# A two-layer attention and feed-forward kernel: loads of the first projection regrouped, feed-forward weights rounded in place during the first attention, its rows normalised in two buffers

**Profile.** How to read it: one execution, slowest core, us unless ns; L and a number is a source line. 1 busy time by engine, 2 the same in 40 slices (tenths; PEclk the granted TensorE clock), 3 DMA queues, 4 the chain that set the end, 5 groups by cost and what they waited for, 6 DMA issues and landing times.

```text
span 2637.2 us, 75795 instructions
## 1 busy us (share of the span) xinstructions
PE 1960.7 (74%) x28615; PEld 1516.9 (58%) x28615; DVE 1709.9 (65%) x3927; ACT 1325.6 (50%) x3412; POOL 853.1 (32%) x652
## 2 busy tenths in 40 slices
PE   0365889888898923965856758887875848899995
PEld 0233778777787812422345435555553747799984
DVE  3955778767776857768677548998986542233344
ACT  0264656555565611367552439999995322233331
POOL 0800445444444514035520001111110318533367
PEclk9687999999999965988988979999998669999998
DMA  5133222212222260000000452222232424344455
GB/s 148 49 116 108 52 52 43 52 37 53 51 47 44 47 188 32 0 0 0 0 0 20 151 139 33 36 33 47 32 48 58 124 53 118 79 92 91 92 106 151
DMA packets 383203, 173.00 MB, mean 66 GB/s; under 512 B 218060, under 2 KB 378342, under 8 KB 382694
## 3 DMA queue, kind: packets, MB, share of 16 engines
q1 hardware_dynamic: 376806, 152.39, 25.4%
q0 software_dynamic: 6144, 16.79, 2.2%
HBM read 87.56 MB, written 62.42 MB: 57 GB/s over the span
## 4 chain that ended last, share of the span: by engine, by line
PE 41%; issue 15%; DVE 15%; POOL 11%; ACT 10%; SPq 3%; DMA 3%; DVEq 1%; POOLq 1%; ACTq 0%
PE psum L1971 6%; PE psum L749 6%; PE psum L733 5%; ACT weights L1151 4%; PE psum L761 3%; PE psum L1983 3%; PE psum L1417 2%; PE psum L1361 2%; PE psum L791 2%; POOL xs_dr L1865 2%; PE psum L256 2%; POOL job_yg L1874 2%; DVE masked_scores L1192 2%; POOL ff_a L1335 2%; POOL xh L1882 2%
## 5 line engine op out<-in xcount | busy, mean ns | idle before, releaser
L685 POOL TENSOR_TENSOR weights<-weights,recip 128x1024 f32<-128x1024 f32 x128 | 242.5, 1895 | 365.6 <-DVE recip L873 365.6
L837 ACT ACTIVATE weights_t<-psum 128x512 f16<-128x512 f32 x256 | 139.6, 595 | 277.5 <-PE psum L761 277.3
L1151 ACT ACTIVATE weights<-masked_scores,negmax 128x256 f32<-128x256 f32 x512 | 254.2, 507 | 22.9 <-DVE negmax L1198 22.9
L867 DVE TENSOR_REDUCE negmax<-psum 128x4 f32<-128x1024 f32 x128 | 156.7, 1224 | 137.3 <-PE psum L749 137.2
L827 ACT ACTIVATE weights<-psum,negmax 128x256 f32<-128x256 f32 x512 | 236.1, 487 | 7.7 <-DVE negmax L867 7.7
L1082 PE MATMUL psum<-ident,weights 128*128 128x128 f32 x1024 | 158.7, 289 | 56.6 <-DVE weights_t L1210 55.3
L733 PE MATMUL psum<-k_pairs,q_blocks 96*32 96x256 f16 x4096 | 152.0, 290 | 56.4 <-issue 43.7
L1192 DVE CUSTOM_DVE_ANT_0 masked_scores<-psum,mask_kept 128x256 f32<-128x256 f32 x512 | 185.3, 418 | 11.6 <-PE psum L1072 10.9
L1971 PE MATMUL psum<-job_xt,xwg 128*128 128x256 f16 (+1 forms) x1278 | 177.2, 276 | 17.8 <-DMA job_xt<-x_parts 10.0
L1361 PE MATMUL psum<-xq_t,wu_t 128*128 x576 | 143.0, 407 | 62.9 <-DVE amax_new L1617 46.4
L1882 POOL TENSOR_TENSOR xh<-xh,xh 128x512 f16<-128x512 f32 (+1 forms) x142 | 128.4, 914 | 189.2 <-ACT xh L2028 188.0
(11 more groups left out here) (293 smaller groups left out, 4458.8 us busy)
## 6 DMA issues: line engine op xcount, KB each, us to landing
xs_dr<-zeros SPq DMA_DIRECT2D x6, 1664.0 KB, 14.4
y_dr<-job_y SPq DMA_DIRECT2D x39, 256.0 KB, 2.5
cin<-in_ctx SPq DMA_DIRECT2D x18, 512.0 KB, 3.9
v_b<-v_dr SPq DMA_DIRECT2D x36, 256.0 KB, 3.1
q_dr<-q_part SPq DMA_DIRECT2D x64, 128.0 KB, 1.9
v_dr<-vo SPq DMA_DIRECT2D x16, 512.0 KB, 2.8
k_dr<-k_part SPq DMA_DIRECT2D x64, 128.0 KB, 1.9
q_blocks<-q_dr SPq DMA_DIRECT2D x108, 64.0 KB, 2.7
```

The lines of the kernel that those rows point to most:

```text
L685: nc.gpsimd.tensor_tensor(t["w"][n % NW][:, :, :], t["w"][n % NW][:, :, :], t["recip"][:, n % 2, :].unsqueeze(2).broadcast_to((P, GC, S)), ...
L1151: ins = nc.scalar.activation(t["w"][n % NW][:, g, :], src, ACT.Exp, bias=t["negmax"][:, n % 2, g:g + 1], accum_out=t["sums"][bb][:, g, col ...
```

**Timings so far.**

| what | value |
|---|---|
| median of three runs | 2641.33 us |
| profiled execution, its own time / its span | 2639.05 us / 2637.2 us |
| busy over the span: TensorE, VectorE, ScalarE, GpSimd | 74%, 65%, 50%, 32% |
| mean granted clock of TensorE | 0.897 |
| windows of the trace: 0 to 60 us (loads, tables) | VectorE busy 20.53 us, GpSimd 1.93 us, granted clock 1.00 |
| 60 to 124 us (first two blocks of projection 0) | TensorE 18.64, VectorE 61.14, GpSimd 58.58 us, clock 0.69 |
| 262 to 974 us (attention 0, loads after it) | TensorE 616.09, VectorE 509.46, GpSimd 306.16 us, clock 0.93 |
| 974 to 1030 us (feed-forward, up to its scale) | TensorE 7.88, VectorE 51.27, GpSimd 31.63 us, clock 0.50 |
| 32 loads of the `pos_k` tables (L499) | issued by SyncE from 39.99 us on, for 20.49 us |
| blocks 3 to 8 of projection 0 | one each 17.1 us (K matmuls at 153.49, 170.58, 187.66) |
| second sequence's loads of attention 0 (L620 to L627) | issued from 264.93 to 278.41 us |
| rounding of the feed-forward weights on GpSimd, four passes of 128x4608 | 7.95, 7.86, 7.87, 7.95 us |
| scaling of a round's weights on GpSimd (L685) | 1.895 us each, 128 times |

**Reference program.**

```python
x = x + xattn0(layernorm(x), ctx, ctx, Wq, bq, Wk, bk, Wv, bv, pos_k, pos_v, W_fc, b_fc)
x = x + ffn0(layernorm(x), w_gate, w_up, w_down)
x = x + xattn1(ctx, ctx, layernorm(x), mask, Wv, Wk, Wq, Wout)
x = x + moe(layernorm(x), ...)

def xattn0(...):
    scores = (q @ k.T + einsum('bnqd,qkd->bnqk', q, pos_k[dist])) / sqrt(16)   # dist clipped to -64..64
    w = softmax(scores)
    heads = w @ v + einsum('bnqk,qkd->bnqd', w, pos_v[dist])
    return hidden(heads) @ W_fc + b_fc

def lpbq_dequant(w):                     # w_gate, w_up: 768x256; w_down: 256x768
    wb = w.reshape(O, I // 32, 32)
    s = max(max(abs(wb), axis=-1) / 7, 1e-12)
    return clip(round(wb / s), -8, 7) * s

def ffn0(x, w_gate, w_up, w_down):
    x = act_qdq(x)                       # scale = max(abs(x)) over the whole of x / 32767
    up, gate = act_qdq(x @ dq(w_up).T), act_qdq(x @ dq(w_gate).T)
    gate = act_qdq(gate * fixed_qdq_u16(sigmoid(gate)))
    return act_qdq(gate * up) @ dq(w_down).T
```

**Patch.**

- x is loaded in four pieces with a semaphore each; only the first goes out ahead of the projection's weights. The weights Wq, Wk, Wv come rearranged by the host so that one transfer each loads them. The 19 small loads and those of `pos_k` and `pos_v` are issued by ScalarE.
- The `pos_v` table is split into f16 parts at its 129 rows on VectorE, and the parts are spread through DRAM; the passes on GpSimd are gone. SyncE issues the table's stores and loads after the first block of the projection, no longer ahead of it.
- The feed-forward weights are loaded at the start of attention 0. VectorE takes their block scales in its rounds 2 to 4, and GpSimd rounds them in place in 12 pieces of 128x1536, four in the first iteration's rounds and eight in the last rounds. VectorE takes the statistics of x (L138) as attention 0 completes each sequence.
- The feed-forward stage transposes its weights first, then normalises its rows in two buffers. Two loads per attention whose data nobody used, at its end, are gone.

```diff
+            def small_loads(act, t):
+                for i, v in enumerate((bq_ap, bk_ap)):
+                    act.dma_start(t["bqk"][:, i, :], v.rearrange("(t h) d -> (h d) t", t=2),
+                                  allow_slow_non_contiguous=True).then_inc(b_loaded, 16)
+                act.dma_start(t["bv"][:, :], bv_ap.rearrange("h d -> (h d)").partition_broadcast(P)
+                              ).then_inc(b_loaded, 16)
+                for half in range(2):
+                    for h in range(H // 2):
+                        act.dma_start(t["pk_ends"][h * DH:(h + 1) * DH, half:half + 1],
+                                      pk_ap[2 * K * half, :].unsqueeze(1)).then_inc(b_loaded, 16)
...
+                        sp.dma_start(t["w_raw"][:, i, :, :], w.rearrange("(t p) n -> p t n", p=P)).then_inc(w_loaded, 16)
...
@@ -234,7 +248,10 @@
                                          t["ks"][i][:, hh, :].rearrange("p (b s) -> p b s", b=2)
                                          ).then_inc(k_stored, 16)
 
-                with sp.Fori(0, NS - 1, 1) as s:
+                step(0)
+                if later is not None:
+                    later()
...
+            def first(act, t):
+                pk, pv = a["L0_xattn_pos_k"], a["L0_xattn_pos_v"]
+                for half in range(2):
+                    act.dma_start(t["pv_ends"][:, half, :], pv[2 * K * half, :].partition_broadcast(P)
+                                  ).then_inc(consts_loaded, 16)
+                act.dma_start(t["pv"][0][:, :], pv[0:2 * K, :]).then_inc(pv_loaded, 16)
+                act.dma_start(t["pv"][1][0:1, :], pv[2 * K:2 * K + 1, :]).then_inc(pv_loaded, 16)
+                act.dma_start(t["pk"][:, :], pk[0:2 * K, :]).then_inc(pk_loaded, 16)
+                act.dma_start(t["pk_last"][0:1, :], pk[2 * K:2 * K + 1, :]).then_inc(pk_loaded, 16)
...
+                sp.wait_ge(pv_step, 6)
+                for part in (HI, LO):
+                    rows, last = (t["pvp"][i][part] for i in range(2))
+                    by_half = extv_dr[part].rearrange("h m d -> m h d")
+                    sp.dma_start(by_half[lo:lo + 2 * K], rows[:, :, :]).then_inc(ext_written, 16)
+                    sp.dma_start(by_half[hi:hi + 1], last[0:1, :, :]).then_inc(ext_written, 16)
+                    for half in range(2):
+                        sp.dma_start(extv_dr[part][half:half + 1, 0:lo, :],
+                                     rows[0:1, half, :].unsqueeze(1).broadcast_to((1, lo, DH))).then_inc(ext_written, 16)
+                        sp.dma_start(extv_dr[part][half:half + 1, hi + 1:2 * S, :],
+                                     last[0:1, half, :].unsqueeze(1).broadcast_to((1, 2 * S - hi - 1, DH))
+                                     ).then_inc(ext_written, 16)
...
+                sp.wait_ge(ext_written, 16 * 12)
+                for kt in range(2):
+                    for part in (HI, LO):
+                        rows = bass.AP(extv_dr[part].tensor, (kt * 2 * S + kt * P + used[kt].start) * DH,
+                                       [[DH, P], [1, n_used * DH]])
+                        sp.dma_start(t["vw"][part][:, kt, :], rows).then_inc(tables_loaded, 16)
...
+                dve.wait_ge(pv_loaded, 32)
+                dve.wait_ge(consts_loaded, 32)
+                for i, n in enumerate((2 * K, 1)):
+                    nc.vector.tensor_tensor(t["pvr"][i][0:n, :, :], t["pv"][i][0:n, :].unsqueeze(1).broadcast_to((n, 2, DH)),
+                                            t["pv_ends"][0:n, :, :], ALU.subtract).then_inc(pv_step, 1)
+                dve.wait_ge(pv_step, 2)
+                for i in range(2):
+                    nc.vector.tensor_scalar(t["pvp"][i][HI][:, :, :], t["pvr"][i][:, :, :], W_UP, None, ALU.mult
+                                            ).then_inc(pv_step, 1)
+                dve.wait_ge(pv_step, 4)
+                for i in range(2):
+                    nc.vector.scalar_tensor_tensor(t["pvp"][i][LO][:, :, :], t["pvr"][i][:, :, :], W_UP,
+                                                   t["pvp"][i][HI][:, :, :], ALU.mult, ALU.subtract).then_inc(pv_step, 1)
...
@@ -568,11 +594,15 @@
 
                 for n in range(LAG):
                     round_(0, n)
+                    if begin is not None:
+                        begin(n)
                 with eng.Fori(0, NIT - 1, 1) as it:
                     for n in range(LAG, LAG + NB2):
                         round_(it, n)
                 for n in range(LAG, LAG + NB2):
                     round_(NIT - 1, n)
+                    if end is not None:
+                        end(n - LAG)
...
+                load_more(sp)
                 for bb in range(2):
                     sp.sem_inc(r_loaded[bb], 16)
...
+                def sequences(it, last):
                     for bb in range(2):
-                        sp.wait_ge(s_ps, it * NB2 + NC * (bb + 1) + 2)
-                        sp.wait_ge(v_padded, it * 2 + bb + 1)
-                        load(sp, t, (it * 2 + bb + 2) % B, bb)
+                        if not last:
+                            sp.wait_ge(s_ps, it * NB2 + NC * (bb + 1) + 2)
+                            sp.wait_ge(v_padded, it * 2 + bb + 1)
+                            load(sp, t, it * 2 + bb + 2, bb)
...
-                rounds(pool, [(1, scale), (2, low_v), (6, sum_heads), (7, low_heads)])
+                rounds(pool, [(1, scale), (2, low_v), (6, sum_heads), (7, low_heads)], begin=lambda n: n >= 4 and round_blocks(pool, 0, n - 4),
+                       end=lambda n: 2 <= n < 10 and round_blocks(pool, 1 + (n - 2) // 4, (n - 2) % 4))
...
@@ -914,8 +949,14 @@
                         ins = nc.vector.scalar_tensor_tensor(xs, psum[:, 7, m * D:(m + 1) * D], 1.0 / W_UP, xs,
                                                              ALU.mult, ALU.add)
                     ins.then_inc(fc_added, 1)
-
-                rounds(dve, [(8, add), (1, reciprocals), (0, maxima), (2, evacuate), (3, heads)])
+                    dve.wait_ge(fc_added, it * 2 + n // NC + 2)
+                    for m in range(2):
+                        i = (it * 2 + n // NC) * 2 + m
+                        ins = nc.vector.bn_stats(stats[:, i, :], x_sb[:, i, :])
+                    ins.then_inc(x_stats, 1)
+
+                rounds(dve, [(8, add), (1, reciprocals), (0, maxima), (2, evacuate), (3, heads)], 
+                       begin=lambda n: 2 <= n < 5 and block_steps(dve, n - 2))
...
-                with sp.Fori(0, B // 2, 1) as it:
+                with sp.Fori(0, B // 2 - 1, 1) as it:
                     for bb in range(2):
                         sp.wait_ge(x_out, it * NB2 + NC * (bb + 1) + 1)
-                        load((it * 2 + bb + 2) % B, bb)
-                for bb in range(2):
-                    sp.wait_ge(in_loaded[bb], 16 * in_dmas * (B // 2 + 1))
+                        load(it * 2 + bb + 2, bb)
...
+            t = {"raw": sb("fw_raw", [P, 3, n], stack=stack), "magic": sb("magic", [P, 1], stack=stack)}
...
+            def sync(sp):
+                for i, nm in enumerate(("L0_ffn_w_gate", "L0_ffn_w_up", "L0_ffn_w_down")):
+                    w = a[nm]
+                    sp.dma_start(t["raw"][:, i, :].rearrange("p (t n) -> p t n", n=w.shape[1]),
+                                 w.rearrange("(t p) n -> p t n", p=P)).then_inc(w_loaded, 16)
...
+            def block_steps(dve, i):
+                if i == 0:
+                    dve.wait_ge(w_loaded, 48)
+                nc.vector.tensor_reduce(t["wam"][:, i, :], blocks(i), X, ALU.max, apply_absolute_value=True
+                                        ).then_inc(w_amax, 1)
+                dve.wait_ge(w_amax, i + 1)
+                nc.vector.tensor_scalar(t["wsc"][:, i, :], t["wam"][:, i, :], 1.0 / W_QMAX, TINY, ALU.mult, ALU.max
+                                        ).then_inc(w_step_done, 1)
+                dve.wait_ge(w_step_done, i + 1)
+                nc.vector.reciprocal(t["wam"][:, i, :], t["wsc"][:, i, :]).then_inc(w_recip, 1)
+
+            def round_blocks(pool, i, step):
+                wam, wsc = (t[n_][:, i, :].unsqueeze(2).broadcast_to((P, n // QBLOCK, QBLOCK)) for n_ in ("wam", "wsc"))
+                magic = t["magic"][:, :].broadcast_to((P, n))
+                flat = t["raw"][:, i, :]
+                if step == 0:
+                    if i == 0:
+                        pool.wait_ge(magic_set, 1)
+                    pool.wait_ge(w_recip, i + 1)
+                    nc.gpsimd.tensor_tensor(blocks(i), blocks(i), wam, ALU.mult).then_inc(w_round, 1)
+                elif step == 1:
+                    pool.wait_ge(w_round, 3 * i + 1)
+                    nc.gpsimd.tensor_tensor(flat, flat, magic, ALU.add).then_inc(w_round, 1)
+                elif step == 2:
+                    pool.wait_ge(w_round, 3 * i + 2)
+                    nc.gpsimd.tensor_tensor(flat, flat, magic, ALU.subtract).then_inc(w_round, 1)
+                else:
```

(156 more changed lines are left out.)

122 lines of the change are left out of this document (34 added, 88 removed).

**Effect.** The edit saved 2.4% of the run time.

The changed kernel takes 2581.93 us (median of four runs, 2579.05 to 2585.06); the kernel before, run beside it, 2643.12 us. The ratio is 0.976, with a 95% interval of 0.9746 to 0.9774. That is faster, but by some 60 us, not the forecast 89, and outside the stated range of 2526 to 2574 us.

A forecast was written before the change was run, and what follows sets the result against it. Neither end bound by arithmetic: VectorE held up by GpSimd, attention 0 bound by TensorE. Projection 0's net 45 us less, attention 0's 18 more and 3 less, attention 1's 4 and feed-forward's 55 less sum to 89: 2551 us, range 2526 to 2574.

The forecast's parts named there:

- The feed-forward stage, forecast 55 us less: Feed-forward stage: the 100.5 us up to the first matmul shrink to about 45 us, 55 us less.
- The forecast's parts of what remains: Feed-forward stage before its first matmul: weights' transposes and splits 18 us, eight blocks at 2.8, scale and first quantisation 4.
- The standing still in projection 0: Projection 0: VectorE's normalisations are held up by GpSimd; without its pos_v passes some 43 us of standing still go.
- The earlier start: Projection 0: VectorE's statistics can start perhaps 20 us earlier.
- as had been feared: Start of projection 0: GpSimd's clears now run there and may hold back some of the 20 us gain.
- The step that failed: Projection 0: SyncE issues the tables' transfers between blocks of 17.1 us, about 18 us lost.
- Attention 0, forecast 15 us more: Attention 0, bound by TensorE: 10 us more waiting for weights, 8 us more moved work, 3 us less at its end.
- The wait for the weights: Attention 0, round 2: VectorE waits for weights whose loads are issued only after 278 us, about 10 us more.
- 8 us more for scales, statistics and rounding: Attention 0: rounding pieces, block scales and statistics mostly fit into idle time, leaving 8 us more.
- 3 less at the end: End of attention 0: its last loads no longer stand ahead of the last stores, 3 us less.
- Attention 1 and the rest: Attention 1: perhaps 4 us less, as last loads no longer stand ahead of the last stores.
- The rival: Standing still has another cause and stays, moved work lies fully on the path: about 2700 us; slower given 0.02.

**Why the prediction was right on the direction and wrong on the size.**

The main cause of the measured outcome is the feed-forward stage: the time from its start to its first gate matmul fell from 100.5 to 45.2 us, which is 55.4 of the 56.9 us between the two profiled executions. The larger part of it is the rounding of the weights on GpSimd, beside which VectorE's first normalisation stood: with the rounding left out of the kernel before, this stretch became 30.1 us shorter and the kernel 32.7 us faster. In the first projection the 38 us that the change won back were lost again to a queue of transfers that it put into the projection's loop; an earlier start by 18.5 us is left there, and attention 0, which took over the moved work, is 19.5 us longer.

- **The feed-forward stage, forecast 55 us less, measured 55.4.** The forecast said that VectorE's first normalisation stood 30 us because GpSimd rounded the weights at the same time. That is right: with the rounding alone left out of the kernel before, the normalisation took 1.60 us instead of 31.67, and the kernel 2611.0 us instead of 2643.7. The statistics (10.55 us) and block scales (6.3) have left the stage too, and two buffers save 3.69 x 2 - 5.79 = 1.6 us in each of four pairs of blocks; with the 30.3 us of standing that is 53.5 of the 55.4. The forecast's parts of what remains hold as well: 18 us for the weights (measured 18.1), eight blocks of 2.8 (22.5 together), 4 for scale and quantisation (4.6).
- **The standing still in projection 0, forecast 43 us recovered: right in kind, a little high.** With GpSimd's passes over the table left out of the kernel before, and its clears moved to the start, the kernel took 38.8 us less. Between the Q matmuls of the first and the third block lay 72.4 us (64.14 to 136.49), where two undisturbed blocks take 34.2, so 38.2 were to be had. (The matmuls at 153.49, 170.58 and 187.66 us, from which the 17.1 us are taken, are Q's too, not K's.) The sum of the two long normalisations, 43 us above undisturbed ones, overstates it: even in an undisturbed block VectorE waits 6.5 us for ScalarE behind its normalisation, so a part of the standing would have been waiting anyway.
- **The earlier start, forecast 20 us, measured 18.5.** VectorE's small operations stood beside GpSimd's clears until 16.97 us, as had been feared.
- **The step that failed: the table transfers in SyncE's queue, forecast 18 us lost, measured 40.8 us of standing, of which 39.5 could be won back.** The forecast took one block of 17.1 us as slack and charged only the rest of about 35 us of issuing. There was no slack. In each steady block of the projection SyncE sends the stores of K and then at once the next context's load, and TensorE already waits for that load. In the trace of the kernel before, SyncE issued K's stores at 155.88 us and the load at 158.36, and TensorE began to transpose it at 162.21 after 1.10 us of waiting. So all 34.2 us of issuing went onto the path. The context load, 4.0 us in the median, then took 9.7 us behind 3.1 MB of table loads, nearly 6 us more: together 40. With the same transfers ahead of the loop the changed kernel took 2550.1 us instead of 2581.9; from GpSimd's queue, 2542.5 us, 39.5 less. Projection 0 therefore gave 18.5 us and not 45: only the earlier start is left, as the recovered 38 us and the new wait cancel.
- **Attention 0, forecast 15 us more, measured 19.5.** The wait for the weights was seen and undersized: 10 us forecast, 14.16 of idle time measured; with the loads issued ahead of the barrier the kernel took 15.4 us less. The rest is near the forecast, which had 8 us more for scales, statistics and rounding and 3 less at the end. From the fourth round's maxima to the last addition the stage takes 684.5 us after 680.2 before, though its tail from the last heads to that addition is 3.7 us shorter: some 8 us for the scales, the statistics and the rounding.
- **Attention 1 and the rest, forecast 4 us less, measured 2.5.**
- **The rival**, that the standing still has another cause and stays, with about 2700 us: refuted by the two kernels without GpSimd's passes.

Corrected for the failed step alone (40.8 for 18), the sum of 89 gives 66 us less; the change's medians show 61.2. With every size as measured (38.2 recovered, 18.5 earlier, 40.8 lost, 19.5 more, 2.5 and 55.4 less) it gives 54, near the 56.9 us between the two profiled executions. The forecast of 2551 us is 1 us below what its own sum gives. The missing slack shows in these lines of the kernel before, SyncE's queue and TensorE:

```profile
155.88 1.96 SPq L233 DMA_DIRECT2D k_dr<-k_part  x4
158.36 0.40 SPq L221 DMA_DIRECT2D cin<-in_ctx  x1
...
162.21 1.09 PE L282 MATMUL psum<-ident,cin 128*128 128x128 f32 x8 [1.10 <-DMA cin<-in_ctx]
```

GpSimd holds VectorE up in a way that can be counted. In the feed-forward stage of the kernel before, the first normalisation has four operations and GpSimd makes four passes beside it; the first two operations together last 15.70 us, from 984.15 to 999.85 us, and GpSimd's passes end at 991.75 and 999.70. So each of these operations waits out one whole pass. One pass is not the limit: in projection 0 a single operation of a normalisation stood for 16.40 us, from 100.86 us on, until a pass and two clears that GpSimd ran one behind the other were over. Timeline of the kernel before, in narrow windows:

```profile
983.80 7.95 POOL L1310 TENSOR_TENSOR fw_q<-fw_raw,fw_amax_t 128x4608 f32<-128x4608 f32 x1 [20.20 <-DVE fw_amax_t L1504]
984.15 7.75 DVE L1542 TENSOR_SCALAR fxn<-x_sb,mv,rstd 128x256 f32 x1 [0.48 <-DVE amax_sofar L1507]
...
100.75 6.05 POOL L474 TENSOR_TENSOR pos_v_by_key<-pos_v_by_query,pos_v_by_key 128x3072 f16<-128x3072 f32 x1
100.86 16.40 DVE L378 TENSOR_SCALAR xn<-x_sb,mv,rstd 128x256 f32 x1
106.73 6.92 POOL L638 MEMSET q_blocks<- 96x8192 f16 x1
113.60 3.51 POOL L640 MEMSET q_rel_blocks<- 128x4096 f16 x1
```

The Trainium skill says in "SBUF — State Buffer", section "Who interferes with whom", that VectorE's two-port operations (a `tensor_scalar` within SBUF can be one) and GpSimd share a pair of ports, that whichever issues first has it for its whole instruction, and that the other stands. The trace agrees, with 7.8 to 8.1 us for each operation of 0.4 in the feed-forward stage; why one operation stood for three of GpSimd's instructions in a row no run here shows.

The rounding is the same work in attention 0 and costs nothing in its steady rounds: with a piece of 2.75 us in every round, VectorE's maxima follow each other by 4.5 us (903.18, 907.70, 912.20), and without one by 4.53 (865.59, 870.12). VectorE's long operations there read PSUM, with at most one input from SBUF, or reduce. By that section an operation with at most one SBUF input outside the two-port modes does not contend with GpSimd, and neither does a reduction; the steady period agrees. Where a sequence ends, a piece stands ahead of GpSimd's split of the heads, for which TensorE waits 3.22 us (at 922.13), against 0.60 at the same place before.

That transfers on another queue save the issuing engine's time, and not the transfers' own, is stated in "DMA: Bandwidth & Descriptors" of the Trainium skill, section "Rules for kernel authors". The runs agree: with the tables on GpSimd's queue SyncE's path was free of the issuing, while the next context's load still took 7.3 us to land instead of the median of 4.0. The 39.5 us saved are the 34.2 us of issuing and the wait for the slow load right behind it.

**What to carry to other kernels.**

A transfer queue in a loop has its own critical path: before placing N issues in it, look at what it sends next and whether someone already waits for that, even by 1 us; if so, there is no slack, and each issue (0.7 us on average here) counts in full. Put one-off transfers ahead of the loop or on the queue of an engine that is idle, and ask for data at least one barrier ahead of the engine that stops for it. GpSimd passes beside short SBUF-to-SBUF `tensor_scalar` operations cost VectorE a whole pass, and once more than one, for each operation; beside operations that read PSUM or reduce they were nearly free here.

**What the runs showed of the hardware that was not expected.**

- GpSimd's queue issued the same 32 small transfers faster than SyncE's: 15.26 us against 20.19 (0.48 against 0.63 each), and VectorE's normalisation beside it stayed at 1.38 us.
- A load of 512 KB took 9.7 us from its issue to the transposes that it released when 3.1 MB had been asked for just ahead of it on the same queue, and 7.3 us to land when they had gone out from GpSimd's queue, the last of them 3 us earlier, against a median of 4.0.
- A plain clear on GpSimd holds VectorE too, not only a pass that reads: two operations on 128x32 values took 6.73 us beside the clears, until the last of them ended. At the start of attention 0 in the kernel before, beside a clear from 257.98 to 264.90 us, a `tensor_scalar` on 128x2 values took 1.99 us, until the clear ended, while VectorE's own clears took 1.76 each and ended while it ran. These are readings of times; no run took the clears alone away.
